# A spectral-mix layer on eight cores: one pair of first-stage jobs and the second transposes change places with the last two network jobs

### Which function is being tuned?

```python
# x: (4, 512, 128, 128) float32; NB = 8 blocks of BS = 64 channels; MODES = (64, 33); LAM = 0.01
Z = jnp.fft.rfft2(x, axes=(-2, -1), norm='ortho')
# Zr, Zi: real and imaginary part of Z, as (b, Hf, Wf, NB, BS)
hr, hi = _complex_linear(Zr, Zi, w1_real, w1_imag, b1_real, b1_imag)
hr = jax.nn.gelu(hr, approximate=False)
hi = jax.nn.gelu(hi, approximate=False)
yr, yi = _complex_linear(hr, hi, w2_real, w2_imag, b2_real, b2_imag)
yr = _softshrink(yr, LAM)            # sign(y) * max(|y| - LAM, 0)
yi = _softshrink(yi, LAM)
Zr_out = jnp.where(mask, yr, Zr)     # mask: the first 64 x 33 frequencies
Zi_out = jnp.where(mask, yi, Zi)
y = jnp.fft.irfft2(Zr_out + 1j * Zi_out, s=(h, w), axes=(-2, -1), norm='ortho')
y = jnp.einsum('oc,bchw->bohw', fuse_w, y)
return x + y
```

### Which lines change?

In all four blocks the second transpose job, `("t", 1)`, moves behind `("l2", 4)`. The pair of `s1` jobs of the next block that stood before `("l2", 4)` moves behind `("l2", 5)`, just ahead of `("i1", 0)`; this touches the first three blocks, since the last has no such pair. The work is the same, and the order of the jobs is the same on every engine.

```diff
 MLP_ORDER = (..., ("l2", 3), ("l1", 5),
-             ("t", 0), ("t", 1), ("l2", 4), ("l2", 5))
-S1_PAIR_BEFORE = (("s2", 0), ("l1", 1), ("l1", 2), ("l1", 3), ("l1", 4), ("l1", 5), ("l2", 4))
+             ("t", 0), ("l2", 4), ("t", 1), ("l2", 5))
+S1_PAIR_BEFORE = (("s2", 0), ("l1", 1), ("l1", 2), ("l1", 3), ("l1", 4), ("l1", 5))
...
         if cb < last:
+            jobs += some_s1(2)
             jobs += [("i1", 0, cb), ("i1", 1, cb), ("t", 2, cb), ("t", 3, cb), ("t", 4, cb)]
             jobs += some_s1(S1_JOBS) + [("i1", 2, cb)] + (last_rows_back(cb) if cb < last - 1 else [])
```

### What did one profiled run look like?

The page is one execution under the profiler, slowest core; times in us unless marked ns, Lnnn a source line. Parts: engine busy times, 40 slices in busy tenths (PEclk is TensorE's granted clock), DMA queues, the critical chain, the costliest instruction groups (busy, mean ns, idle before and its releaser), DMA issues.

```text
span 485.4 us, 9811 instructions; the slowest of 8 cores (480.9 to 485.4 us)
## 1 busy us (share of the span) xinstructions
PE 448.0 (92%) x3992; PEld 365.7 (75%) x3992; DVE 292.4 (60%) x594; ACT 191.2 (39%) x368; POOL 93.2 (19%) x93
## 2 busy tenths in 40 slices
PE   2569999899998999989996889999999999999996
PEld 2569888578785887758763568888888888888885
DVE  0222356743567445684588487777777777777762
ACT  1122567735677456774696222221222122112210
POOL 2000000100001000000020154334433443344330
PEclk9997999999999999999999999999999999999999
DMA  7999148895455945867214479777777776765113
GB/s 205 325 342 322 57 146 256 291 290 197 150 214 198 337 184 168 274 259 259 59 49 174 101 232 286 270 241 245 251 261 258 235 255 219 241 218 221 72 59 130
DMA packets 49563, 103.76 MB, mean 214 GB/s; under 512 B 3056, under 2 KB 35824, under 8 KB 41584
## 3 DMA queue, kind: packets, MB, share of 16 engines
q1 hardware_dynamic: 49072, 102.08, 62.8%
q0 software_dynamic: 448, 1.06, 0.9%
HBM read 69.58 MB, written 33.55 MB: 212 GB/s over the span
## 4 chain that ended last, share of the span: by engine, by line
PE 77%; DVE 9%; DMA 6%; ACT 3%; issue 3%; POOL 1%; SPq 1%; DVEq 0%; POOLq 0%
PE ps L379 12%; PE ps L381 12%; PE ps L380 12%; PE ps L429 10%; PE ps L404 10%; PE ps L415 6%; PE ps L417 6%; PE ps L373 6%; DMA xbuf<-xw 6%; PE ps L463 3%; DVE E_lo L616 2%; ACT shrunk L533 2%; DVE modes L606 2%; PE ps L437 1%; DVE V L631 1%
## 5 line engine op out<-in xcount | busy, mean ns | idle before, releaser
L379 PE MATMUL ps<-u_hi,fuse_hi 128*128 128x512 f32 x256 | 101.0, 395 | 2.9 <-POOL u_lo L698 1.9
L380 PE MATMUL ps<-u_lo,fuse_hi 128*128 128x512 f32 x256 | 100.8, 394 | 0.0
L381 PE MATMUL ps<-u_hi,fuse_lo 128*128 128x512 f32 x256 | 100.7, 394 | 0.0
L404 PE MATMUL ps<-cst,xbuf 128*64 128x66 f32 x2048 | 73.3, 234 | 20.0 <-DMA xbuf<-xw 15.9
L404 PEld LDWEIGHTS ps<-cst,xbuf 128*64 128x64 f32 x2048 | 68.5, 147 | 28.0 <-issue 21.8
L698 POOL TENSOR_TENSOR u_lo<-fuse_raw,u_hi 128x512 fp32r<-128x512 f32 x32 | 41.7, 1305 | 108.6 <-ACT u_hi L498 96.0
L379 PEld LDWEIGHTS ps<-u_hi,fuse_hi 128*128 128x128 f32 x256 | 48.2, 188 | 12.1 <-issue 2.5
L381 PEld LDWEIGHTS ps<-u_hi,fuse_lo 128*128 128x128 f32 x256 | 48.2, 188 | 10.8
L380 PEld LDWEIGHTS ps<-u_lo,fuse_hi 128*128 128x128 f32 x256 | 48.2, 188 | 8.4
L498 ACT ACTIVATE u_hi<-modes 128x512 fp32r<-128x512 f32 x32 | 20.2, 632 | 87.0 <-DVE modes L593 87.0
L698 POOL TENSOR_TENSOR u_lo<-modes,u_hi 128x512 fp32r<-128x512 f32 x32 | 41.2, 1288 | 67.3 <-ACT u_hi L498 52.6
(11 more groups left out here) (49 smaller groups left out, 519.8 us busy)
## 6 DMA issues: line engine op xcount, KB each, us to landing
xbuf<-xw SPq DMA_DIRECT2D x31, 1024.0 KB, 8.5
et<-spill SPq DMA_DIRECT2D x64, 256.0 KB, 5.2
xbuf<-xp SPq DMA_DIRECT2D x16, 1024.0 KB, 9.1
out<-ot_even SPq DMA_DIRECT2D x8, 1024.0 KB, 6.9
spill<-E_hi SPq DMA_DIRECT2D x14, 512.0 KB, 4.5
spill<-E_lo SPq DMA_DIRECT2D x14, 512.0 KB, 4.7
out<-modes SPq DMA_DIRECT2D x7, 1024.0 KB, 7.0
xbuf<-xw SPq DMA_DIRECT2D x2, 512.0 KB, 8.0
```

The source lines that it names most:

```text
L379: mm(mix_out(o), w_hi, u_hi[m % 2][:, k, :], start=(k == 0), stop=False)
L380: mm(mix_out(o), w_hi, u_lo[m % 2][:, k, :], start=False, stop=False)
L381: return mm(mix_out(o), w_lo, u_hi[m % 2][:, k, :], start=False, stop=(k == CB - 1))
L404: last = mm(bank(n, i // 4)[h0:h0 + H // 2, (i % 4) * SN:(i % 4 + 1) * SN], xc[:, q % XB, c0 + i, h0:h0 + H // 2], f_w, start=True, stop=True)
```

### How long did it take before?

| | before |
|---|---|
| median of runs | 487.21 us (486.32 the fastest) |
| profiled execution: time, span of its slowest core | 487.14 us, 485.4 us |
| busy TensorE / VectorE / ScalarE / GpSimd | 448.0 / 292.4 / 191.2 / 93.2 us |
| granted TensorE clock, over the cores | 0.984 to 0.996 |
| chain that ended last, by engine | PE 77%, DVE 9%, DMA 6%, ACT 3%, issue 3% |

### What was expected?

The prediction took TensorE to bound the kernel; 1.2 us over three blocks plus 2.2 us in the last made 3.4 us on 487.2 us, so 490.5 us was forecast, with a range of 486.0 to 494.0 us.

### What happened to the run time?

The edit cost 1.2% of the run time.

The changed kernel took 492.91 us (median of its runs; 492.24 us the fastest) against 487.57 us for the kernel before in the same measurement: a ratio of 1.0117, with a 95% interval from 1.009 to 1.0144, so some 5 us slower. The ratio leaves out the executions above 500 us (two of six of the changed kernel, one of six of the kernel before), which are a slower state of the chip that both kernels show. The profiled execution took 492.25 us, and the span of its slowest core is 490.5 us (485.4 us before).

The account below looks back on a forecast made before the run.

Parts of the forecast that it names:

- the sign: Whole kernel: slower by 3.4 us on 487.2 us, with a chance of 0.96 for a time within 2%.
- the place: Ahead of the inverse jobs: about 1.2 us lost over the first three blocks and 2.2 us in the last.
- the wait at the third transposes goes: Third transposes, all four blocks: their wait behind the last network job's subtractions, 3.5 us in all, should go.
- an equal wait comes ahead of the first inverse job in the first block: First block: TensorE waits some 1.2 us for the second transposes' copies, instead of 1.1 us at the transpose.
- the first three blocks lose 1.2 us together: First three blocks: inverse jobs, low parts and next VectorE copies end 0.2 to 0.6 us later, about 1.2 us together.
- the last block's first inverse job starts 2.3 us later: Last block: the copies that the first inverse job waits for, until 255.78 us before, end about 2.3 us later.
- the later jobs of the last block move along by 2.2 us: Last block: the later wait of 3.10 us on VectorE's copies moves by about 2.2 us; all output tiles follow.
- The way to the other side: Transposes: if VectorE and ScalarE keep up, the waits vanish, 3.5 us faster, about 484 us; chance of faster 0.01.

### Why was the prediction right on the sign and the place, and too small by the clock?

The forecast was 490.5 us from 487.2 us, so 3.3 us slower, within 486 to 494 us; measured were 492.91 us against 487.57 us, 5.3 us slower. The place and the mechanism were as forecast. No term of the forecast stood for TensorE's clock, and it was the width of the range that held this.

The main cause of the slowdown: in the last channel block the move of the second transposes behind the fifth network job puts their copies on VectorE behind that job's four ScalarE passes and two subtractions. The first inverse job there starts 2.30 us later (8.07 us after the first transposes, 5.77 us before), and because TensorE idles 3.54 us ahead of it instead of 1.29 us, the granted clock falls to its lower level and the first two inverse jobs take 5.37 us instead of 3.67 us. With this part of the change alone the kernel took 1.0109 times the time before (1.0092 to 1.0126), the whole change 1.0117 (1.009 to 1.0144).

- **That the wait at the third transposes goes** (3.5 us in all four blocks): right. The changed kernel's list of waits no longer has it.
- **That an equal wait comes ahead of the first inverse job in the first block** (1.2 us forecast for 1.1 us removed): right. It measured 1.16 us for 1.08 us. The engines take the jobs in one order, so whatever is put before a copy on VectorE delays it, even when its input is long there: TensorE had finished the second transposes at 84.2 us, and VectorE, idle for 1.71 us in between, copied them from 87.03 us. The Trainium skill, on the page "TensorE: Matmul & The Clock Gate", section "Architectural detail: the array is 16× 32×32, not 1× 128×128", states that the queues of ScalarE and VectorE are strictly first in, first out; this trace agrees, with those 2.8 us.
- **That the first three blocks lose 1.2 us together**: right within the measurement. With the whole change in these blocks and the old order in the last the kernel took 1.002 times the time (1.0005 to 1.0036), 0.2 to 1.8 us, and the trace has 0.33 us in the first block (97.58 against 97.25 us).
- **That the last block's first inverse job starts 2.3 us later**: right, 2.30 us in the traces.
- **That the later jobs of the last block move along by 2.2 us**: this is the term that was mis-sized, 3.8 us instead of 2.2. It took the two inverse jobs at the 3.67 us that they had behind a wait of 1.3 us. They took 5.37 us in the profiled core, and the third inverse job came 4.76 us later (269.77 against 265.01), of which 1.0 us comes from the first three blocks and 3.8 us from the last block: the later start, and 1.7 us of lower clock. The trace of the kernel before had the hint: the second pair of inverse jobs, the same eight instructions behind a wait of 3.10 us, took 5.37 us there. The clock as cause is shown: with three matmuls that nobody reads put into the wait, the granted clock stayed at 1.00 and the jobs took 3.67 us on all eight cores.
- **The way to the other side** (VectorE and ScalarE keep up and the waits simply vanish, 3.5 us faster): it did not come about for the whole change, but for one of the two moves it holds. With the pair of first-stage jobs moved behind the last network job, and the second transposes left in place, the kernel took 0.9943 times the time (0.9923 to 0.9963): the copies run before the subtractions, the wait at the third transposes is filled with first-stage work, and 0.88 us is saved in the first block (14.19 against 15.07 us from VectorE's first copy to the third inverse job), which over three blocks makes 2.6 us.

So the change holds two moves that work against each other. The pair of first-stage jobs is work of another block that waits for nothing here, put where TensorE would wait: that gains. The second transposes feed the very next stage, and behind the network job they are delayed by that job's evacuation: that loses the gain and some 1 us more in the three blocks that have the pair, and about 5 us in the one that has none.

What stays open: which cores get the lower clock behind a given wait, and for how long, varies (see the last section), and the time is that of the slowest core. With the second transposes moved in the last block alone, the kernel lost 5.1 us, where 3.8 us were expected from the trace of the changed kernel. On its slowest core the clock took more than the 1.7 us that were put in: the first two inverse jobs took 6.53 us, and in the first output tile a second fall of the clock cost about 1.5 us. Why that core and not another is open.

### What carries over to other kernels?

When engines take their jobs in one common order, price a move by what it puts ahead of each evacuation on the other engines, not by the engine that waits now: a wait filled at one place can come back as long as before (here 1.16 us for 1.08 us) if the copies that feed the next stage now stand behind a longer job. Move work that nobody waits for into the gap, and leave the producer of the next stage early. Where a move makes TensorE's idle time longer, look in the trace for the same instructions behind a wait of that length: what they took there is their price, not what they take behind a short one. Look on all cores, since the price differs between them.

### What did the runs show of the hardware?

A longer wait cost more than its own length, by the granted clock behind it. Behind idle times of 0.92 to 1.29 us the first two inverse jobs of the last block ran at the upper level on all eight cores of each kernel that has such a wait there (3.67 us for eight instructions). Behind 3.1 us the next two ran at it on some cores only (1 of 8 in the kernel before, 3 of 8 with the change in the first three blocks alone, 4 of 8 with the moved pair of first-stage jobs alone), and behind 3.4 to 3.6 us 3 of 40 such pairs of inverse jobs did. Where the clock fell, the two jobs took 5.06 to 6.74 us. In the kernel before they took 3.67 us on one core and 6.70 us on another, behind the same 3.09 us. The Trainium skill, on the page "TensorE: Matmul & The Clock Gate", section "What's actually happening", tells of two levels, 1.2 GHz when idle and 2.4 GHz when busy; the stretch of the changed kernel at a granted clock of 0.50 agrees. Three matmuls that nobody reads, 2.79 us in all and within a wait that was there anyway, kept the upper level.

A short wait was no safeguard everywhere. In the first output tile the granted clock fell to its lower level on 12 of the 48 profiled cores, though no wait of TensorE between the start of the mix and the fall was longer than 2.02 us; a core with a wait of 2.16 us at that place kept the upper level. So the length of one wait did not decide it there.
